# Token-major normalisation on ACT as scale and shift instead of on POOL

## What was changed

POOL no longer forms `xn` of sequences two and on. It forms `shift = minus_mean * rstd` (128x4), and ACT computes `xn = rstd * xt + shift` as four 128x128 activations (Identity, scale and bias from columns), placed in ACT's list between the sigmoids of the first and the second gate.

```diff
+        shift = sb2("shift", [P, NB])
...
-            def norm_apply(b):
+            def norm_shift(b):
                 p = b % 2
-                pool.wait_ge(xt_loaded[b], 16)
                 pool.wait_ge(rstd_ready, b + 1)
-                if b >= 2:
-                    pool.wait_ge(z_psum_ready, b - 1)
-                for n in range(NB):
-                    nc.gpsimd.tensor_scalar(xn[p][:, n], xt[b][:, n], minus_mean[p][:, n:n + 1], rstd[p][:, n:n + 1],
-                                            ALU.add, ALU.mult).then_inc(xn_ready[b], 1)
+                nc.gpsimd.tensor_tensor(shift[p][:], minus_mean[p][:], rstd[p][:], ALU.mult).then_inc(shift_ready, 1)
...
             for b in range(B):
                 if b + 1 < B:
                     rsqrt_var(b + 1)
-                    norm_apply(b + 1)
+                    norm_shift(b + 1)
                 low_h(b, 0)
...
+            def norm_apply(b):
+                p = b % 2
+                act.wait_ge(xt_loaded[b], 16)
+                act.wait_ge(shift_ready, b)
+                if b >= 2:
+                    act.wait_ge(z_psum_ready, b - 1)
+                for n in range(NB):
+                    nc.scalar.activation(xn[p][:, n], xt[b][:, n], ACT.Identity, bias=shift[p][:, n:n + 1],
+                                         scale=rstd[p][:, n:n + 1]).then_inc(xn_ready[b], 1)
...
             for b in range(B):
                 sigmoid_gate(b, 0)
+                if b + 1 < B:
+                    norm_apply(b + 1)
                 sigmoid_gate(b, 1)
                 token_keys(b)
                 round_h(b, 0)
```

More of the change, by code:

```diff
@@ L130, in build @@
         rstd_ready = sem("rstd_ready")
+        shift_ready = sem("shift_ready")
         xn_ready = [sem(f"xn{b}_ready") for b in range(B)]
```

## What the kernel has to compute

```python
xn = _layernorm(x, axis=-1)          # (x - mean) / sqrt(var + 1e-5)
x = x + _L0_attn_ref(xn, ...) + _L0_ffn_ref(xn, ...)

# attention, in 4 blocks of 128 tokens
v = xn @ Wv * (1.0 - DECAY)
k = sigmoid(xn @ Wk + bk); q = sigmoid(xn @ Wq + bq)
a = einsum('bntd,bnsd->bnts', q, k) * decays
y = einsum('bnts,bnsv->bntv', a, v)
kv_blk = einsum('bntd,bntv->bndv', k, v * decays[T_BLK - 1, :, None])
kv = einsum('nm,bmdv->bndv', block_decays, shifted(kv_blk))
y2 = einsum('bntd,bndv->bntv', q, kv) * decays[:, :1]
attn = (y + y2) @ Wo

# FFN
h = silu(xn @ wg.T) * (xn @ wu.T)
ffn = h @ wd.T
```

## Where the time went without the edit

| What | Before |
| --- | --- |
| median of 3 runs | 100.47 us (100.33 to 101.05) |
| the profiled execution's own time | 100.29 us |
| its span | 98.5 us |
| PE busy | 92.2 us, 94% |
| DVE busy | 74.3 us, 75% |
| ACT busy | 54.0 us, 55% |
| POOL busy | 54.8 us, 56% |
| granted TensorE clock | 1.0 throughout |
| `xn` on POOL (L223), 28 products | 12.1 us, 448 ns each |
| `rstd` on POOL (L214), 8 powers | 8.3 us, 1039 ns each |
| ACT sigmoid of a gate, 128x512, no column operand (L269) | 598 ns |
| ACT sigmoid of the queries, 128x512, bias from a column (L261) | 688 ns |

### One profiled run, no edit

The page is one execution under the profiler, slowest core; times in us unless marked ns, Lnnn a source line. Parts: engine busy times, 40 slices in busy tenths (PEclk is TensorE's granted clock), DMA queues, the critical chain, the costliest instruction groups (busy, mean ns, idle before and its releaser), DMA issues.

```text
span 98.5 us, 1581 instructions
## 1 busy us (share of the span) xinstructions
PE 92.2 (94%) x540; PEld 75.6 (77%) x540; DVE 74.3 (75%) x173; ACT 54.0 (55%) x98; POOL 54.8 (56%) x85
## 2 busy tenths in 40 slices
PE   3978989999999999999999999999999999999960
PEld 3967579876998589858987798769985898688840
DVE  0686669968898769966996889687996695679940
ACT  3454777472757287636745374727672775357200
POOL 3071897569654965396558855696539663405000
PEclk9999999999999999999999999999999999999999
DMA  2964330000710054003600090006000410020003
GB/s 62 316 235 169 133 124 0 7 0 0 254 69 0 0 161 169 0 0 114 209 0 0 9 306 11 0 0 213 0 0 0 137 76 7 0 87 22 0 7 107
DMA packets 4617, 7.39 MB, mean 75 GB/s; under 512 B 512, under 2 KB 1792, under 8 KB 4608
## 3 DMA queue, kind: packets, MB, share of 16 engines
q1 hardware_dynamic: 4032, 6.75, 20.7%
q10 hardware_dynamic: 576, 0.53, 1.8%
HBM read 5.18 MB, written 2.10 MB: 74 GB/s over the span
## 4 chain that ended last, share of the span: by engine, by line
PE 82%; DVE 5%; DMA 4%; ACT 3%; issue 2%; SPq 1%
PE ps_a L524 7%; PE ps_o L502 7%; PE ps_z L536 6%; PE ps_o L481 6%; PE ps_o L484 5%; PE ps_a L533 5%; PE ps_z L551 5%; DMA ffn_int<-in_ffn_w 4%; PE ps_t L452 4%; PE ps_g L484 3%; PE ps_g L481 3%; PE ps_u L484 3%; PE ps_u L481 3%; PE ps_t L521 3%; PE ps_q L481 2%
## 5 line engine op out<-in xcount | busy, mean ns | idle before, releaser
L228 POOL TENSOR_TENSOR h_lo<-h,h_hi 128x512 fp32r<-128x512 f32 x22 | 28.5, 1294 | 27.4 <-ACT h_hi L273 27.4
L357 DVE SCALAR_TENSOR_TENSOR silu_g<-ps_g,sig_g 128x512 f32<-128x512 f32 x16 | 11.0, 686 | 7.8 <-ACT sig_g L269 7.8
L273 ACT CAST h_hi<-h 128x512 fp32r<-128x512 f32 x24 | 14.7, 613 | 1.2 <-DVE h L363 1.2
L223 POOL TENSOR_SCALAR xn<-xt,minus_mean,rstd 128x128 f32<-128x128 f32 x28 | 12.1, 448 | 1.2 <-issue 1.0
L269 ACT ACTIVATE sig_g<-ps_g 128x512 f32<-128x512 f32 x16 | 9.6, 598 | 5.8 <-PE ps_g L484 5.8
L269 ACT ACTIVATE sig_g<-ps_q 128x512 f32<-128x512 f32 x8 | 4.8, 598 | 13.2 <-PE ps_q L484 13.2
L481 PE MATMUL ps_o<-h_lo,ffn_hi 128*128 128x512 f32 (+1 forms) x24 | 11.4, 473 | 0.0
L363 DVE SCALAR_TENSOR_TENSOR h<-ps_u,silu_g 128x512 f32<-128x512 f32 x16 | 11.0, 686 | 0.3
L261 ACT ACTIVATE qT<-ps_q,qk_f 128x512 f32<-128x512 f32 x8 | 5.5, 688 | 9.3 <-PE ps_q L471 8.7
L334 DVE BATCH_NORM_STATS2 stats<-xt 128x6 f32<-128x128 f32 x32 | 6.9, 277 | 3.2 <-DMA xt<-in_x_tok 3.2
L484 PE MATMUL ps_o<-h_hi,ffn_hi 128*128 128x512 f32 (+1 forms) x24 | 9.2, 382 | 0.0
(11 more groups left out here) (98 smaller groups left out, 212.6 us busy)
## 6 DMA issues: line engine op xcount, KB each, us to landing
xf<-in_x_feat SPq DMA_DIRECT2D x8, 256.0 KB, 2.9
xt<-in_x_tok SPq DMA_DIRECT2D x7, 256.0 KB, 2.7
out_y<-y_out SPq DMA_DIRECT2D x7, 256.0 KB, 2.1
ffn_int<-in_ffn_w SPq DMA_DIRECT2D x3, 192.0 KB, 4.1
out_y<-y_out SPq DMA_DIRECT2D x2, 128.0 KB, 2.2
qk_f<-in_qk_w ACTq DMA_DIRECT2D x1, 129.0 KB, 3.3
decay_c<-in_decay ACTq DMA_DIRECT2D x1, 128.5 KB, 4.5
xt<-in_x_tok ACTq DMA_DIRECT2D x1, 128.0 KB, 2.7
```

Of the source, the lines that this page charges most:

```text
L223: nc.gpsimd.tensor_scalar(xn[p][:, n], xt[b][:, n], minus_mean[p][:, n:n + 1], rstd[p][:, n:n + 1], ALU.add, ALU.mult).then_inc(xn_ready[b ...
L228: nc.gpsimd.tensor_tensor(h_lo[:, c], h[:, c], h_hi[:, c].bitcast(F32), ALU.subtract).then_inc(h_lo_ready[c], 1)
L273: nc.scalar.copy(h_hi[:, c], h[:, c]).then_inc(h_hi_ready, 1)
L357: nc.vector.scalar_tensor_tensor(silu_g[:, c], gate_bank[c][:], SCALE, sig_g[:, c], ALU.mult, ALU.mult).then_inc(silu_ready, 1)
```

## Forecast, written ahead of the run

The prediction took PE, busy 94% of the span, to bound the kernel. It added 0.4 us lost in the first sequence and nothing later to 100.47, giving 100.9 us, range 100.3 to 102.2.

## Timing with the edit

New time over old: 1.0203, so slower.

| What | Before | After |
| --- | --- | --- |
| median | 100.59 us (4 runs, 100.33 to 101.05) | 102.70 us (4 runs, 102.39 to 102.95) |
| ratio | | 1.0203, 95% interval 1.0154 to 1.0253 |
| span of the profiled execution | 98.5 us | 101.0 us |
| PE busy, share of the span | 92.2 us, 94% | 94.2 us, 93% |
| DVE busy | 74.3 us | 70.7 us |

A forecast was written before the change was run, and what follows sets the result against it.

The forecast's parts named there:

- PE bounds, and POOL's normalisation lies in slack: Whole kernel: PE is busy 94% of the span, its waits almost unbroken matmuls; removing POOL's normalisation buys nothing.
- When ACT could start: Later sequences: the shift is ready near 54.95 and ACT ends its four activations near 56.2.
- The cost of the four activations: ACT's added normalisation: 0.25 to 0.35 us for each activation, 1.0 to 1.4 us for four.
- I expect nothing lost: Later sequences: second sigmoid 0.75 us late, but keys, low part of h and state sum still in time; no loss.
- three users: Later sequences: keys arrive before PE wants them, low part of h has 1.08 us slack, state sum stays about 0.1 ahead.
- the 0.1 us of the forecast: Later sequences: DVE's state sum was said to stay about 0.1 us ahead of PE.
- The first sequence: Second sigmoid starts 1.6 us late, the token keys follow it, and PE loses about 0.4 us.
- the 1.15 of the forecast: First sequence: the four activations on ACT start near 13.85, when the shift ends, and end near 15.0.
- Its slack of 1.2 us: First sequence, token keys: of the second sigmoid's 1.6 us lateness, some 1.2 us was taken as slack.
- The way named as the strongest to end slower: Activations take 0.45 us without overlap; sigmoid 1.3 late, 0.4 lost in six sequences, about 103.3 us; slower by over 1%: 0.33.

## Looking back

### Why the prediction was wrong

It said 100.9 us (100.3 to 102.2), no change; the kernel took 102.70 and was 2% slower.

**The main cause.** In ACT's list the normalisation stands ahead of the second gate's sigmoid and waits for a shift that POOL delivers 1.3 us after ACT is free. The second sigmoid is then 1.04 us late in each later sequence, with it DVE's silu, and the masking of the attention tile behind it 0.56 us late. In the first sequence the sigmoid is 2.0 us late. PE may not overwrite the bank `ps_a` with the key-value products until the masking has read it, so it stands still: 0.231 us in each of six sequences and some 0.48 of the 1.18 us lost in the first. The other 0.70 us there is PE's wait for the token keys, which ACT makes behind the same sigmoid. Three runs show both ends of this chain. With nothing but the masking moved ahead of that silu, the changed kernel took 100.82 us, 0.29% over the kernel before (100.45 beside these runs). With the same four activations put into the kernel before and no wait, it took 100.49 us, and with POOL forming the shift and the four waiting for it 103.25 us.

**PE bounds, and POOL's normalisation lies in slack: right.** Taking it off POOL (54.8 to 43.9 us busy) brought nothing that a run could show: the kernel of 103.25 us, in which POOL kept it and ACT waited all the same, loses 0.311 us a sequence against 0.231, and the 0.08 between them is how much later ACT started there.

**When ACT could start: right to 0.1 us.** The shift was forecast ready at 54.95, which is 0.08 us ahead of the start of the second gate's last product (55.03 in the kernel before). In the changed kernel it was ready at 24.88 beside that product at 25.04, 0.16 ahead, and the four started at 24.96.

**The cost of the four activations: too small.** The forecast was 0.25 to 0.35 us each and 1.2 us for four. One took 483 ns, and four moved the next instruction by 1.56 us, 0.39 each, so the second sigmoid was 1.04 us late and not 0.75. The forecast's own figures made more than it used: 0.277 us, plus 0.09 for each of two column operands, less 0.1 for the overlap, is 0.36 each and 1.43 for four. The duration is read from this group of the changed kernel's ACT (line, op, shapes, count, busy us, mean ns, idle before):

```profile
L288 ACT ACTIVATE xn<-xt,shift,rstd 128x128 f32<-128x128 f32 x28 | 11.5, 483 | 8.7 <-POOL shift L221 8.7
```

The Trainium skill, in "ScalarE: Activation LUTs", section "What ACT_TABLE_LOAD costs", gives 186 ns + 0.833 ns an element, some 93 ns for each column operand, and an overlap of about 93 ns back to back. An estimate by it is 186 + 107 + 186 = 479 ns and 0.386 us from one to the next; this trace agrees, with 483 ns and 0.39.

**"I expect nothing lost" in the later sequences: the step that failed.** The forecast tested the late sigmoid against three users, the token keys, the low part of h and the state sum, and all three did hold, the keys narrowly: in the changed kernel they were done at 27.57 and the weights that wait for them were loaded at 27.66. With the masking moved ahead of the silu, the keys stayed as late, h and the state sum came later still, and no loss was left in a later sequence. (The state sum had more in hand than the 0.1 us of the forecast: in the kernel before it ended 0.50 us ahead of its products.) It passed over the fourth, PE's wait for `att_ready` ahead of the key-value products. It is easy to miss, as the products do not read `att`: the wait guards the bank that they write. In the kernel before the masking ended at 26.30 and the products began at 26.78, and the first weights for them were loaded at 26.67, so 0.37 us lay between. In the changed kernel the masking ended at 28.41 and the weights followed after 0.06 us, so only some 0.31 of the 0.37 were in hand, and a masking 0.56 late used that up. The weight load stood at 28.47 in the changed kernel and not at 26.67 + 1.56 = 28.23, which is the loss. The low cost of the four activations hides the loss as well. With the sigmoid 0.75 us late, as forecast, the masking would have been 0.56 - 0.29 = 0.27 late, within the 0.31 in hand, and nothing lost; with 1.04 the three users that were looked at still held. So either error by itself, the low cost or the wait passed over, hides this loss. That is worked out and was not run.

**The first sequence: right kind, wrong size.** A loss of about 0.4 us for the token keys was forecast, and 1.18 us were lost. With only the masking moved 0.70 of it stayed, which is the keys' part; the other 0.48 is the same wait for the bank. The keys' part was low by 0.3, because the second sigmoid was 2.0 us late and not 1.6: the four took 1.56 us and not the 1.15 of the forecast. Its slack of 1.2 us was no plain reading either: it had the keys done at 14.77 and wanted at 15.82, which is 1.05. It came near what was measured (2.0 - 0.7 = 1.3) because the keys followed the sigmoid closer than before, after 0.48 us and not 0.79. With the second sequence's `xn` left on POOL the whole 1.18 us was gone from the first sequence, and the kernel took 101.92 us.

**The way named as the strongest to end slower** had 1.3 us of lateness and a loss of 0.4 us in each sequence, through h and the state sum. The outcome lay between it and the forecast, by another wait. By its own rows the low part of h, with 1.08 us in hand, would have been 0.2 late and not 0.4.

Engines that work in order are what makes this possible. In the first sequence the second gate was ready for ACT near 13.78 (13.40 before, plus 0.38), yet ACT stood idle until 14.21, as the head of its list waited for the shift. The Trainium skill, in "Perfetto Trace Analysis", section "Tensor Engine Instruction (MATMUL, LD_WEIGHTS)", calls ACT, DVE and GPSIMD strict first-in first-out; this trace agrees.

### What to carry to other kernels

Work moved into another engine's idle time costs nothing only if its inputs are there when the idle time begins: here the same four activations cost 0.3% without their wait and 2.8% with it. Put side by side when the input lands, when the gap ends and how long the work takes at the distance between starts, operands counted. For what is then late, follow every semaphore that hangs on it to the end, those too that guard the reuse of a bank and not a value; where one has the least slack, a swap in a third engine's list (the masking ahead of the silu) can take it off the path.

### What the runs showed of the hardware, unexpected

DVE's first state sum, 128x128 from SBUF, took 801 ns in the median before and 458 after, and 283 in the last sequence. Before, it starts under a POOL subtraction and ends 0.14 us after that one does (0.15 in the changed kernel); after, the two overlap less. First the kernel before, in its fourth sequence, then the changed kernel in its second (timelines):

```profile
49.18 1.30 POOL L228 TENSOR_TENSOR h_lo<-h,h_hi 128x512 fp32r<-128x512 f32 x1 [0.98 <-ACT h_hi L273]
...
49.82 0.80 DVE L373 SCALAR_TENSOR_TENSOR state<-kv 128x128 f32<-128x128 f32 x1
```

```profile
29.75 1.29 POOL L225 TENSOR_TENSOR h_lo<-h,h_hi 128x512 fp32r<-128x512 f32 x1 [0.31 <-ACT h_hi L270]
...
30.72 0.47 DVE L382 SCALAR_TENSOR_TENSOR state<-kv 128x128 f32<-128x128 f32 x1
```

The sum ends at 50.62 beside POOL's 50.48, and at 31.19 beside 31.04: it seems to be held until POOL's instruction is through. With the masking moved, the first sequence's sum took 0.67 us and ended 0.15 after POOL's, too. That was not tested by itself. It fits that the state sum came no later against PE's use of it than before, though DVE reached it later: its second step ended 0.50 us ahead of PE's use before (50.95 and 51.45) and 0.71 after (31.51 and 32.22).
